# Expert results scattered to token rows while the slots run; two DRAM rows a channel for keys and queries; layer 2 ranks its tokens ahead of the shared branch

## The diff under test

Token rows carry 16 more floats (`ROW = D + 16`), the first of which holds the row's own place in the result: 1 + k*T + token. After the slots' rows are loaded, GpSimd turns that number into an index (an empty row goes to a spare row behind the results), and scatters each slot's result to `back` as soon as it is copied. The shared branch's result is scaled by the gate when it is copied and added to x by GpSimd during the slots. `collect` loads `back` by plain DMAs of four tiles and adds in one operation a tile and expert. Keys and queries have two rows a channel in DRAM; the attention makes the repeated row by a second load or a broadcast. In layer 2 the router's scores, ranks and places come ahead of the shared branch's chunks.

```diff
             def store_keys(u):
                 l, b = units[u]
-                for row, part in ((0, 0), (2, 0), (1, 1)):
...
+                sp.wait_ge(k_high, NP * (u + 1))
+                sp.dma_start(scratch["k"][l, b * P:(b + 1) * P, 0], k_part[:, u % KR, 0]).then_inc(k_stored[u], 16)
+                sp.wait_ge(k_low, NP * (u + 1))
+                sp.dma_start(scratch["k"][l, b * P:(b + 1) * P, 1], k_part[:, u % KR, 1]).then_inc(k_stored[u], 16)
 
             def store_queries(n):                       # the same for the queries, and in project_queries
-                for row, part in ((0, 0), (1, 0), (2, 1)):
...
@@ attend
-                    sp.dma_start(k_st[at, slot, 0:S],
+                    sp.dma_start(k_st[both, slot, 0:S],
                                  scratch["k"][l, channels, :, keys.slice(0, S)].rearrange("d r s -> (d r) s"))\
                         .then_inc(landed, 16)
-                    sp.dma_start(q_st[at, slot],
-                                 scratch["q"][channels, :, a * HALF:(a + 1) * HALF].rearrange("d r q -> (d r) q"))\
+                    sp.dma_start(k_st[rest, slot, 0:S], scratch["k"][l, channels, 0, keys.slice(0, S)])\
                         .then_inc(landed, 16)
+                    sp.dma_start(q_st[both, slot],
+                                 scratch["q"][channels, 0, own].unsqueeze(1).to_broadcast([DK, PART, HALF]))\
+                        .then_inc(landed, 16)
+                    sp.dma_start(q_st[rest, slot], scratch["q"][channels, 1, own]).then_inc(landed, 16)
@@ route_and_share, gpsimd
+            pool.memset(x_n[:, :, D:ROW], 0.0).then_inc(numbered, 1)
+            pool.wait_ge(numbered, 1)
             for k in range(K):
+                if k == 0:
+                    pool.tensor_copy(x_n[:, :, D], const["index"][:, 0:QT]).then_inc(numbered, 1)
                 pool.wait_ge(placed, k + 1)
                 for t in range(QT):
+                    g = t // 4
+                    if k and t % 4 == 0:
+                        pool.wait_ge(scattered[g], 64 * k)
+                        pool.tensor_copy(x_n[:, t:t + 4, D], const["index"][:, k * QT + t:k * QT + t + 4])\
+                            .then_inc(numbered, 1)
...
@@ route_and_share, tensor
             last.then_inc(logits_ready, 1)
+            if l == 1:
+                rank()
             pe.wait_ge(w_in, 48)
...
-                if c == 0:
+                if c == 0 and l == 0:
                     rank()
@@ route_and_share, scalar
+            def score():
+                act.wait_ge(logits_ready, 1)
+                act.activation(scores[:, :, :], r_bank[:, :, :], ACT.Copy if l == 0 else ACT.Sigmoid).then_inc(logits_act, 1)
             round_x(0)
+            if l == 1:
+                score()
             act.wait_ge(w_in, 48)
...
-                    act.activation(acc[:, n], y_bank[n % 2][:, :], ACT.Copy).then_inc(y_copied, 1)
+                    act.activation(acc[:, n], y_bank[n % 2][:, :], ACT.Copy, scale=const["gates"][:, 2 + l:3 + l])\
+                            .then_inc(y_copied, 1)
@@ route_and_share, vector
-            for c in range(2):
-                split_x(c)
+            if l == 0:
+                split_w()
+                for c in range(2):
+                    split_x(c)
             dve.wait_ge(logits_act, 1)
...
                 dve.tensor_tensor(chosen[:, :, :], picked[:, 0], picked[:, 1], ALU.add).then_inc(chosen_ready, 1)
+                split_w()
+                for c in range(2):
+                    split_x(c)
...
+            if l == 1:
+                place_tokens()
+                weigh()
             for c in range(NC):
...
-                if c == 0:
+                if c == 0 and l == 0:
                     place_tokens()
@@ run_slots, gpsimd (the stores of the results by SyncE go)
+            for s in range(NS):
+                if s + 2 < NS:
+                    aim(s + 2)
+                pool.wait_ge(y_copied, s + 1)
+                pool.wait_ge(aimed, s + 1)
+                pool.indirect_dma_start(scratch["back"][l][:, :],
+                                        bass.IndirectOffsetOnAxis(ap=target[:, s:s + 1], axis=0), y_sb[:, s % 2], None)\
+                    .then_inc(y_stored[s % 2], 16)
@@ run_resident_slots, gpsimd
+            for s in range(HEAD + 1, NS):
+                send(s - HEAD)
+                stage_rows(s)
+                if s >= NS - QT // 4:
+                    t = 4 * (s - NS + QT // 4)
+                    pool.tensor_tensor(x_now[:, t:t + 4], x_now[:, t:t + 4], acc[:, t:t + 4], ALU.add).then_inc(summed, 1)
+            for s in range(NS - HEAD, NS):
+                send(s)
+            pool.wait_ge(y_stored, 16 * NS)
@@ collect
-            for t in range(QT):
-                for k in range(K):
-                    pool.indirect_dma_start(back[:, k, t], None, scratch["back"][l][:, :],
-                                            bass.IndirectOffsetOnAxis(ap=place[:, k, t:t + 1], axis=0))\
-                        .then_inc(gathered[t], 16)
...
+            for n in range(4):
+                for k in range(K):
+                    a = 1 + k * T + 4 * n * P
+                    sp.dma_start(back[:, k, 4 * n:4 * n + 4],
+                                 scratch["back"][l][a:a + 4 * P, :].rearrange("(t p) d -> p t d", p=P)).then_inc(landed[n], 16)
...
+            def add(t, k, done):
+                by = const["gates"][:, 2:3] if l == 0 else weight[:, k, t:t + 1]
+                dve.scalar_tensor_tensor(out=x_now[:, t], in0=back[:, k, t], scalar=by, in1=x_now[:, t], op0=ALU.mult,
+                                         op1=ALU.add).then_inc(done, 1)
```

More of the change, by code:

```diff
@@ L1439, in first_best, with split_w @@
                 then(dve.tensor_tensor(picked[:, k], eno, best[:, 1].unsqueeze(2).to_broadcast(wide), ALU.is_equal))
[L1441 to L1444, removed]
+            def split_w():
+                for which in range(2):
+                    dve.wait_ge(w_rounded, which + 1)
+                    dve.tensor_tensor(w_low[:, which].bitcast(F32R), w_up[:, which], w_high[:, which], ALU.subtract)\
+                        .then_inc(w_split, 1)
             def split_x(c):
@@ L1474, in _ @@
                 for k in range(K):
-                    then(dve.tensor_tensor(weight[:, k], row_k[:, k], best[:, 3], ALU.mult))
+                    then(dve.scalar_tensor_tensor(out=weight[:, k], in0=row_k[:, k], scalar=const["gates"][:, 3:4],
+                                                  in1=best[:, 3], op0=ALU.mult, op1=ALU.mult))
             def place_tokens():
@@ L1540, in run_slots @@
         w_dn = sc.sb("w_dn", [FW, 2, FT, D], F32)
-        rows = sc.sb("rows", [P, 2, D], F32)
+        rows = sc.sb("rows", [P, 2, ROW], F32)
+        index, target = sc.sb("index", [P, NS], F32), sc.sb("target", [P, NS], I32)
         x_high, x_low = (sc.sb(f"x_{n}", [P, 2, DB, P], F32) for n in ("high", "low"))
@@ L1554, in run_slots @@
         rows_in = [sc.sem("rows_in0"), sc.sem("rows_in1")]
-        y_stored = [sc.sem("y_stored0"), sc.sem("y_stored1")]
+        indexed, aimed, summed = sc.sem("indexed"), sc.sem("aimed"), sc.sem("summed")
+        y_stored = const["returned"][l]
         x_turned, x_rounded, x_split = sc.sem("x_turned"), sc.sem("x_rounded"), sc.sem("x_split")
@@ L1619, in _, with aim @@
                     body(j + u, (3 + u) % 2)
[L1620 to L1624, removed]
+            sp.wait_ge(y_copied, NS - 2)
+            load_down(NS - 1, (NS - 1) % 2)
+        @block.gpsimd
+        def _(pool):
+            def aim(s):
+                slot, spare = s % 2, const["index"][:, m.K * QT + s:m.K * QT + s + 1]
+                pool.wait_ge(rows_in[slot], (s - slot) * 8 + 16)
+                pool.tensor_scalar(index[:, s:s + 1], rows[:, slot, D:D + 1], 0.0, spare, ALU.is_equal, ALU.mult)\
+                    .then_inc(indexed, 1)
+                pool.wait_ge(indexed, 2 * s + 1)
+                pool.tensor_tensor(index[:, s:s + 1], index[:, s:s + 1], rows[:, slot, D:D + 1], ALU.add)\
+                    .then_inc(indexed, 1)
+                pool.wait_ge(indexed, 2 * s + 2)
+                pool.tensor_copy(target[:, s:s + 1], index[:, s:s + 1]).then_inc(aimed, 1)
+            aim(0)
+            aim(1)
+            for t in range(0, QT, 4):
+                pool.tensor_tensor(x_now[:, t:t + 4], x_now[:, t:t + 4], acc[:, t:t + 4], ALU.add).then_inc(summed, 1)
[7 more added lines that the diff above has]
+                    .then_inc(y_stored[s % 2], 16)
             for n in range(2):
-                sp.wait_ge(y_stored[n], 16 * ((NS + 1 - n) // 2))
+                pool.wait_ge(y_stored[n], 16 * ((NS + 1 - n) // 2))
         @block.tensor
@@ L1814, in run_resident_slots @@
         h_turned, h_copied = sc.sem("h_turned"), sc.sem("h_copied")
-        y_ready, y_copied, y_stored = sc.sem("y_ready"), sc.sem("y_copied"), sc.sem("y_stored")
```

(86 more changed lines are left out.)

104 lines of the change are left out of this document (51 added, 53 removed).

## The computation

```python
# T = 2048 tokens, D = 256, 1601 keys, 16 heads of 16, 8 experts
x = x + tanh(g_xattn[0]) * L0_xattn(layernorm(x), ctx, ctx, mask, ...)   # masked attention
x = x + tanh(g_ffn[0])   * L0_ffn(layernorm(x), ...)                    # top 1 of 8, F = 1024
x = x + tanh(g_xattn[1]) * L1_xattn(layernorm(x), ctx, ...)             # attention, no mask
x = x + tanh(g_ffn[1])   * L1_ffn(layernorm(x), ...)                    # top 2 of 8, F = 192

# L0_ffn: shared = geglu(xf, w1s, w2s, w3s); idx = argmax(xf @ Wg)
#         final = sum over e of where(idx == e, geglu(xf, W1[e], W2[e], W3[e]), 0); shared + final
# L1_ffn: scores = sigmoid(x @ W_gate_router); _, sel = top_k(scores + expert_bias, 2)
#         w = the two scores, normalised to sum 1
#         out = silu(x @ Wg_s) * (x @ Wu_s) @ Wd_s
#         out[tok] += w * (silu(x[tok] @ Wg[e]) * (x[tok] @ Wu[e]) @ Wd[e])   for both experts e
```

## Baseline

| what | us |
|---|---|
| measured, median of 3 (lowest to highest) | 1796.72 (1796.28 to 1798.78) |
| the profiled execution's own time, its span | 1804.55, 1802.8 |
| preparation: first attention memset starts at | 127.58 |
| layer 1: last slot result copied; first gather; last statistics end | 813.12; 816.47; 840.28 |
| layer 1 collect, VectorE: addition, scaled addition, statistics of one tile | 0.41, 0.48, 0.43 |
| layer 2 queries: last VectorE operation starts; attention's first memset | 868.81; 875.78 |
| layer 2: first matmul of the shared branch; last copy of its result | 1554.13; 1602.74 |
| layer 2: slots' rows (39 tiles of 128 KB) issued from; all landed by | 1616.53; 1634.08 |

### Profiler output for the unedited kernel

The page is one execution under the profiler, slowest core; times in us unless marked ns, Lnnn a source line. Parts: engine busy times, 40 slices in busy tenths (PEclk is TensorE's granted clock), DMA queues, the critical chain, the costliest instruction groups (busy, mean ns, idle before and its releaser), DMA issues. The chain is left out here.

```text
span 1802.8 us, 23804 instructions
## 1 busy us (share of the span) xinstructions
PE 1484.4 (82%) x7833; PEld 870.4 (48%) x7834; DVE 1172.1 (65%) x2309; ACT 853.5 (47%) x1537; POOL 139.7 (8%) x248
## 2 busy tenths in 40 slices
PE   4658999869896999992499999999999997848870
PEld 3323333458785888882153333433433434725540
DVE  5738999463112777766399999999999946502335
ACT  3214777521212565641217777777777783211110
POOL 2000000002000000003100000000000000161116
PEclk9787999969998999996659999999999998779995
DMA  8954222120004899961722221112111100533114
GB/s 299 401 190 115 49 55 55 50 71 33 15 1 180 297 344 335 340 241 50 222 70 70 44 38 33 24 24 43 28 23 24 24 1 1 133 111 108 44 47 137
DMA packets 108715, 196.88 MB, mean 109 GB/s; under 512 B 9006, under 2 KB 80419, under 8 KB 108615
## 3 DMA queue, kind: packets, MB, share of 16 engines
q1 hardware_dynamic: 99377, 167.59, 30.0%
q0 software_dynamic: 6912, 25.71, 4.1%
q10 hardware_dynamic: 2326, 2.31, 0.4%
HBM read 144.69 MB, written 50.36 MB: 108 GB/s over the span
## 5 line engine op out<-in xcount | busy, mean ns | idle before, releaser
L1096 DVE TENSOR_REDUCE attend_piece_max<-attend_p_bank 128x1 f32<-128x400 f32 (+3 forms) x1280 | 668.7, 588 | 68.5 <-PE attend_p_bank L979 56.2
L1076 ACT ACTIVATE attend_probs<-attend_s_bank 128x512 f32<-128x512 f32 (+1 forms) x1053 | 549.4, 605 | 232.6 <-PE attend_s_bank L993 232.3
L979 PE MATMUL attend_p_bank<-attend_k_st,attend_q_st 62*128 62x400 f32 (+2 forms) x1280 | 416.3, 435 | 54.5 <-DMA attend_k_st<-ones_rows 50.0
L993 PE MATMUL attend_s_bank<-attend_q_st,attend_k_st 64*128 64x512 f32 (+1 forms) x1053 | 390.4, 446 | 28.3 <-ACT attend_probs L1076 13.9
L993 PEld LDWEIGHTS attend_s_bank<-attend_q_st,attend_k_st 64*128 64x128 f32 (+1 forms) x1053 | 167.8, 183 | 335.0 <-ACT attend_probs L1076 327.3
L1010 PE MATMUL attend_o_bank<-attend_probs,attend_v_st 128*32 128x512 f32 (+1 forms) x2176 | 290.9, 607 | 2.2 <-ACT attend_probs L1076 2.1
L979 PEld LDWEIGHTS attend_p_bank<-attend_k_st,attend_q_st 62*128 62x128 f32 x1280 | 209.1, 194 | 103.6 <-issue 52.0
L1713 DVE TENSOR_TENSOR slots_w_low<-slots_w_up,slots_w_high 128x2048 fp32r<-128x2048 f32 x46 | 105.1, 2287 | 46.2 <-ACT slots_w_high L1709 46.2
L1523 DVE TENSOR_TENSOR share_hid<-share_b_bank,share_g_act 128x512 f32<-128x512 f32 (+1 forms) x40 | 27.6, 691 | 123.7 <-PE share_b_bank L1374 103.2
L1709 ACT ACTIVATE slots_w_high<-slots_w_up 128x2048 fp32r<-128x2048 f32 x46 | 87.7, 1909 | 6.2 <-DMA slots_w_up<-in_L_ffn_W_dram 6.1
L1669 PE MATMUL slots_y_bank<-slots_w_dn,slots_hid_t 128*128 128x256 f32 x368 | 83.2, 379 | 1.0 <-DVE slots_hid_t L1720 1.0
(11 more groups left out here) (250 smaller groups left out, 1786.5 us busy)
## 6 DMA issues: line engine op xcount, KB each, us to landing
slots_w_up<-in_L_ffn_W_dram SPq DMA_DIRECT2D x46, 1024.0 KB, 7.5
slots_w_dn<-in_L_ffn_W_dram SPq DMA_DIRECT2D x23, 1024.0 KB, 5.8
prep_raw<-in_mask_BxSxS_ik_dram POOLq DMA_DIRECT2D x16, 800.5 KB, 9.8
attend_q_st<-q_rows SPq DMA_DIRECT2D x64, 192.0 KB, 4.8
k_rows<-prep_k_part SPq DMA_DIRECT2D x12, 800.5 KB, 7.7
attend_k_st<-k_rows SPq DMA_DIRECT2D x32, 300.2 KB, 5.8
q_rows<-prep_q_part SPq DMA_DIRECT2D x12, 512.0 KB, 11.2
sorted<-keep_zeros SPq DMA_DIRECT2D x6, 1024.0 KB
```

The costliest lines, as they stand in the source:

```text
L979: last = pe.matmul(bank[:, 0:even(kn)], q_st[rows, slot, t * P:(t + 1) * P].bitcast(F32R), k_st[rows, slot, k0:k0 + even(kn)].bitcast(F32R ...
L993: last = pe.matmul(out, k_st[rows, hs, kt * P:kt * P + kn].bitcast(F32R), q_st[rows, hs, q0:q0 + CH].bitcast(F32R), start=True, stop=not m ...
L1076: act.activation(probs[0:kn, (kt + hs) % RING, q0:q0 + CH], score_bank(i, h, hs, kt, c)[0:kn, :], ACT.Exp).then_inc(exp_done, 1)
L1096: dve.tensor_reduce(dst, bank_of(i, n)[:, 0:kn], AX.X, ALU.max).then_inc(entry_done, 1)
```

## Expected

Stages separated by barriers count separately, and layer 2's collecting, paced by GpSimd's gathers, sets the end. Terms 20 + 2 + 4 + 4 + 2.5 - 1 - 1 = 30.5 us off 1796.7 give 1766 us, between 1752 and 1779.

## Measured

The kernel now needs 1.6% less time.

| kernel | median us (lowest to highest) | ratio, 95% interval |
|---|---|---|
| before, timed beside the change | 1796.78 (1796.28 to 1798.78) | 1 |
| changed | 1768.99 (1767.45 to 1770.06) | 0.9843 (0.9826 to 0.986) |

What follows compares the result with a forecast made beforehand.

Steps and rivals of the forecast that it cites:

- Layer 2's collecting: At the kernel's end: plain loads under additions replace 32 gathers paced by GpSimd, about 20 us saved.
- Preparation: Stage before layer 1's attention, bound by transfers: fewer key and query stores save 4 us before 105 us, 4 at its end.
- The doubled attention loads cost 1 us: In the attention of the layers: loading with twice as many loads was counted as 1 us lost.
- The slots of layer 1: Layer 1's expert slots: scatters go behind the slots, where GpSimd otherwise only copies 0.4 us; no term in the sum.
- the strongest way to the other side: Scatters delay each of 62 slots by 0.5 us or more, shared branch ends 8 us later: about 1812 us; slower 0.03.
- Layer 1's collecting: Adding results in layer 1: VectorE's pace falls from 1.31 us a tile to about 1.0, 2 us saved.
- Layer 2's query stores: Layer 2's query stage: stores lose 2.1 MB, 2.5 us saved.
- The router's order: Layer 2's router: scatters start perhaps 1 us earlier, GpSimd's numbering takes that back, shared branch starts later: 1 us lost.

## Looking back

### Why the forecast of 1766 us came close, and which of its steps failed

**The outcome.** The kernel takes 1768.99 us against 1796.78, and the main cause is that layer 2's collecting, which adds the experts' results to the tokens at the kernel's end, no longer waits for 32 indirect gathers paced by GpSimd. From the last slot's result to the end of the span it took 52.1 us and takes 29.8. With only these gathers put back the kernel took 1788.51 us, 19.5 of the 27.8 us. The second cause is the two DRAM rows a channel for keys and queries: with three rows and their four loads a head back alone it took 1776.26 us, 7.3 us more. Together they are 26.8 us; in the rest, gains and losses cancel.

**Layer 2's collecting, forecast at 20 us: right in its mechanism, 2 us too small.** The forecast read the old end as GpSimd's pace, 1.26 us a gather, and the new one as loads under additions. The trace shows the last scatter landing ahead of the barrier (2.7 us more up to the first load, forecast 2), 6.5 us to the first quarter (forecast 5), and 13.0 us for 32 additions (forecast 17; one alone takes 0.48 us, but in a row they start 0.40 us apart): 22.3 us in all. The slots of layer 2, which now carry the 39 scatters, took 117.6 us from the first result to the last, against 117.3 before.

**Preparation, forecast to give 4 us early and 4 us at its end: right in kind, both terms too large.** The end of the stage moved from 127.58 to 123.53, 4.1 us in all, and with three rows back alone it was at 127.39. The stores saved before 105 us were worth 1.5 us: the first of the last key stores is issued at 110.38 instead of 111.86. From there to the end of the stage it takes 13.2 us instead of 15.7, and that is the end's gain, 2.6 us.

**"The doubled attention loads cost 1 us": this step failed, on both sides.** The starts of the two attentions got shorter, by 3.3 and 4.8 us (layer 2: 18.3 to 13.5 us from the first memset to the first matmul), and with three rows and four loads a head back they took 12.6 and 18.9 us again. The forecast had no such term. Why they are shorter wasn't isolated: a head's loads carry the same bytes in both kernels, in eight loads instead of four. But within layer 1's attention eight issues a head take SyncE 4.3 to 4.7 us where four took 1.7 to 2.3, the last load lands 2.0 to 2.8 us behind the last issue, and TensorE waited for it 14 times, 11.2 us in all, which it hadn't done before. The stage grew from 202.8 to 209.8 us. With four loads a head (the four smaller ones and their products left out) it took 202.4 us, and the kernel 1759.42 us, 9.6 us less; with three rows in four loads it took 202.6 us at the full 576 KB a head, so it is the number of loads and not their bytes. All that preparation and the attention's start had gained, 7.3 us, was given back there: the stage's output is finished at 342.4 us, as with three rows (342.6) and before (342.7). In layer 2, where a head has some 38 us (605.1 over 16) and not some 13 (202.8 over 16), the same eight loads cost nothing (605.1 us with eight, 605.0 with four), and there the rows' gain stays.

**The slots of layer 1: put at nothing in the sum, and so the second missed loss.** The forecast held a delay of the slots for the strongest way to the other side, by scatters, at 0.5 us a slot. It was 6.0 us in all, and mostly not by scatters. GpSimd's four additions of the shared branch's result ran together with VectorE's first weight splits (the operation that makes the low part of an expert's weights), and the splits took 4.08 us instead of 2.29; the first result came 4.2 us later than before. With the additions recorded ahead of the first slots' indices, in VectorE's idle time, it came 3.7 us sooner and the kernel took 1763.56 us, with an interval that overlaps the changed kernel's. The rest of the slots took 1.8 us more, 0.08 us for each of 22, and layer 2's 0.3 us in all. No run takes the scatters alone out of layer 1's slots, so their own price isn't shown; what shows is that everything changed there together costs no more than this a slot. The other half of that rival, a shared branch that ends 8 us later, came true in layer 2 (85.6 us behind the norm against 76.0), but the scatters of the token rows still end after it (86.2, against 84.9 before), and so it cost little. The rival's own terms, 22 us saved in collecting and 31 and 8 us lost, give about 1814 us and not 1812.

**Layer 1's collecting, forecast at 2 us: right in kind, too small.** It gave 6.3 us. The addition and the statistics of a tile, with one operation fewer between them, take 0.72 us when they follow each other (1.31 us before), where the forecast took 1.0.

**Layer 2's query stores, forecast at 2.5 us: right.** The pair of traces has only 1.1 us, but in the four other traces in which queries and attention are stored in two rows this stage took 32.1 us, 2.3 less than the 34.4 before, and with three rows back 37.2.

**The router's order, forecast as a loss of 1 us: not seen.** With the old order alone the kernel took 1770.51 us (1766.84 to 1773.24), which can't be told from 1768.99. Its trace has the first scatter 1.4 us later than the changed kernel's and the first staged slot 0.8 us later. Against the kernel before, the stretch from the norm to the first staged slot grew from 93.9 to 95.4 us, but it took 93.0 to 95.5 in the four other traces with the new order, so this is no loss by the order. The forecast was right in that the shared branch now ends close to the last scatter.

**Why the total held.** In the two traces, gains missed (3.3 and 4.8 us at the attentions' starts, 4.3 in layer 1's collecting, 2.3 in layer 2's) are 14.7 us, losses missed or gains not had (6.0 net in layer 1's attention, 6.0 in its slots, 3.9 in preparation, 1.4 by query stores) are 17.3 us, and the small stages add 1.2 us of gain. The forecast of 1766 us missed 1768.99 by 3 us because these nearly cancel, which is luck, and not because each term was known; of the terms, only layer 2's collecting, two thirds of the sum, and its query stores were right in cause and about in size.

### What to carry to other kernels

Work that GpSimd does one descriptor list at a time should stand where another engine sets the pace, behind the slots here, and the stage after it then needs only plain loads: here that stage got 22.3 us shorter, and the 39 slots with the scatters 0.3 us longer. Loads cut into twice as many smaller ones are paid on the issuing engine: read the time from the first issue to the last landing against the time a stage gives it, since layer 2's heads had room for it and layer 1's had not. Before elementwise work is given to an idle GpSimd, look at what VectorE does in those microseconds: the 9.23 us of additions fitted just ahead of VectorE's first split, in a stretch where VectorE did a single operation of 0.42 us.

### What the runs showed of the hardware that was not expected

**GpSimd and VectorE take turns.** In the timeline of the changed kernel two of VectorE's splits and four of GpSimd's additions together last 13.47 us; alone the additions take 9.23 us and two splits 4.49, in sum 13.72. One behind the other they fill the stretch: each waited for the other engine's to end. The Trainium skill says in "SBUF — State Buffer", section "Who interferes with whom", that a VectorE instruction with two SBUF inputs contends with a GpSimd instruction that reads SBUF, as its second input comes by a shared read interface; the traces agree, since both of these read two tensors in SBUF and 2.29 us became 4.08.

**A scatter's issue waits too.** Of layer 1's 23 scatters 21 come while a split runs, and take 2.84 us instead of the 0.97 of the last two. They land 6.9 us after their issue in the median, against 2.4 us in layer 2; the longer issue is 1.9 us of that, and the rest isn't told apart from the weight loads that run at the same time. The changed kernel's timeline, first such a pair, then the last scatter, with no split beside it:

```profile
602.22 2.28 DVE L1772 TENSOR_TENSOR slots_w_low<-slots_w_up,slots_w_high 128x2048 fp32r<-128x2048 f32 x1
602.58 2.84 POOL L1681 DMA_INDIRECT back<-slots_y_sb,slots_target  x1 [6.42 <-DVE slots_y_sb L1828]
...
810.51 0.97 POOL L1681 DMA_INDIRECT back<-slots_y_sb,slots_target  x1 [4.57 <-DVE slots_y_sb L1828]
```

The split ends at 604.50 and the scatter at 605.42, 0.92 us later, about what it needs alone, and so it is with all 21 (0.91 to 0.94 us). It holds up GpSimd; the split beside it took 2.28 us, as long as alone. GpSimd has idle time in these slots, so it stayed nearly free. The Trainium skill states in the same section that a DMA stalled by a VectorE operation is one whose descriptors GpSimd makes; these rows agree as to whose DMA it is. It also reports there a probe in which a `tensor_tensor` did not stall a DMA, and infers as the reason that such an operation takes only the read interface while making descriptors needs the write interface. The split is a `tensor_tensor` with two inputs in SBUF, and the scatter beside it took 2.84 us instead of 0.97: for an indirect DMA the measurement here says otherwise, and it decides.

**What an issue on SyncE costs differs, and not by its shape alone.** In layer 1's attention a load of queries made by a broadcast took 0.64 us to issue and a plain one of the remaining rows 0.57, where the contiguous load before took 0.42 us; loads of keys took 0.32 to 0.37. With the four smaller loads left out, one load of keys took 0.33 us and the next, of the same shape, 0.52.
